# Value projection of an attention and mixture-of-experts kernel in a phase of its own, with seven block products

### What is the reference?

```python
Q = (q @ Wq.T + bq).reshape(bs, sl, H, HD)      # q = layernorm(x), H = 16, HD = 64
K = (k @ Wk.T + bk).reshape(bs, sl, H, HD)      # k = v = ctx_2048
V = (v @ Wv.T + bv).reshape(bs, sl, H, HD)
score = jnp.einsum('bshd,bsgd->bshg', Q, K)
weight = jax.nn.softmax(score, axis=-1)
attn = jnp.einsum('bshg,bsgd->bshd', weight, V).reshape(bs, sl, nf)
x = x + tanh(g_xattn) * (attn @ Wo.T + bo)
# then x + tanh(g_ffn) * (shared expert + top 6 of 64 routed experts)
```

### What was edited?

V of all 16 blocks is computed first, in a phase of its own, and stays in HBM for all tokens; then the attention phase runs with 16 positions a block (Q and K alone). In the value phase a block of 256 tokens, the 1024 inputs and the 1024 outputs are each cut in two halves, and seven products of half blocks (`A11, S2, A12, S3, S1, A22, S4`, each 4 x 3 matmuls of 512 columns) with sums and differences of the inputs and of the weights replace eight. GpSimd forms the sums of the inputs and, once, most of those of the weights; VectorE adds the products up as it empties the banks. The weights of Q and K are loaded and split meanwhile. In the attention phase the positions of the pairs move, the split of the probabilities becomes one instruction per part, a new step on GpSimd (`place_probs`) writes them to their squares by a product with a mask, the attention results are copied by ScalarE alone, and the four pairs of the last block are attended within routing.

```diff
-UNITS = QKC + 4
+UNITS = QKC
-PAIR = [0, 5, 10, 16]
-SUMMED, TURNED, SPLIT, WEIGHED = 1, 2, 3, 5
-PAIR_OWN = (20, 23)
+PAIR = [1, 5, 8, 11]
+SUMMED, TURNED, SPLIT, WEIGHED = 1, 2, 3, 4
+SEVEN = 7
+A11, S2, A12, S3, S1, A22, S4 = range(SEVEN)
+HALF = KC // 2
...
+def value_phase(nc, sem, at, shared, ctx_t, w_qkv, b_v, v_dram):
...
+    def sync_program(sp, ahead):
...
+        for i in range(NBLK):
+            if i >= 1 and i + 1 < NBLK:
+                sp.wait_ge(sums_made, 4 * i)
+                sp.wait_ge(xo_lo_made, SEVEN * (i - 1) + A22 + 1)
+                load_ctx(i + 1, slice(0, KC), c_par_landed[(i + 1) % 2])
+            for m in weights_at(i):
+                load_w(m)
+            if i >= 1:
+                store(i - 1, C12)
+            ahead(i)
+            for which in (C11, C22, C21):
+                store(i, which)
+        store(NBLK - 1, C12)
...
+    def gpsimd_program(pool, ahead):
...
+        for i in range(NBLK):
+            if i >= 1:
+                split_v(i - 1, C12)
+            if i + 1 < NBLK:
+                add_up(i + 1, (S1, S3, S2, S4))
+            ahead(i)
+            for which in (C11, C22, C21):
+                split_v(i, which)
+                if which == C11:
+                    move_u3(i)
+        split_v(NBLK - 1, C12)
...
+    def scalar_program(act, ahead):
+        def split_x(i, j):
+            ready(act, i, j)
+            act.wait_ge(multiplied, max(SEVEN * (i - 1) + j + 1, 0))
+            act.activation(xo_hi[:, j], source(i, j), ACT.Copy).then_inc(xo_hi_made, 1)
...
+        for i in range(NBLK):
+            for j in range(SEVEN):
+                if i + 1 < NBLK:
+                    split_x(i + 1, j)
+                if j == 0 and i >= 1:
+                    split_v(i - 1, C12)
+                if j == 3:
+                    split_v(i, C11)
+                if j == 5:
+                    split_v(i, C22)
+                if j == 6:
+                    split_v(i, C21)
+                for s, m in zip((1, 4), weights_at(i)):
+                    if s == j:
+                        split_w(m)
...
+    def vector_program(dve, ahead):
...
+        for i in range(NBLK):
+            for j in range(SEVEN):
+                if (i, j) not in ((0, A11), (0, S2)):
+                    after(i, j)
+                if i + 1 < NBLK:
+                    split_x(i + 1, j)
...
+    def tensor_program(pe):
+        def product(i, j):
+            pe.wait_ge(xo_lo_made, SEVEN * i + j + 1)
...
+            for k in range(HALF):
...
+                pe.matmul(out, ch, wh, start=(k == 0), stop=False)
+                pe.matmul(out, ch, wl, start=False, stop=False)
+                last = pe.matmul(out, cl, wh, start=False, stop=(k == HALF - 1))
+            last.then_inc(multiplied, 1)
...
+        def place_probs(a, i):
+
+            pool.wait_ge(probs_lo_made, a.times(NP, i + 1))
+            pool.sem_inc(apart, 1)
+
+            pool.wait_ge(attn_made, a.times(2 * NP, 2 * (i - 1)))
+            pool.sem_inc(apart, 1)
+            pool.tensor_tensor(
+                probs_t[:, i % 2].rearrange("p y g (k c) -> p (y g) k c", c=SQ),
+                sc_w[:, i % 2].rearrange("p y g c -> p (y g) c").unsqueeze(2).broadcast_to([P, 2 * GROUPS, P // SQ, SQ]),
+                own_square[:].unsqueeze(1).broadcast_to([P, 2 * GROUPS, P // SQ, SQ]), ALU.mult
+            ).then_inc(probs_placed, 1)
...
         def split_probs(a, i):
-            for k in range(P // SQ):
-                dve.wait_ge(probs_hi_made, a.times(NP * P // SQ, i * (P // SQ) + k + 1))
-                hi, lo = (square(probs_t, k)[:, i % 2, w, :, k * SQ:(k + 1) * SQ] for w in range(2))
-                last = dve.tensor_tensor(lo, square(sc_t, k)[:, i % 2], hi, ALU.subtract)
-            last.then_inc(probs_lo_made, 1)
+            dve.wait_ge(probs_hi_made, a.times(NP, i + 1))
+            dve.tensor_tensor(sc_w[:, i % 2, 1], sc_t[:, i % 2], sc_w[:, i % 2, 0], ALU.subtract
+                              ).then_inc(probs_lo_made, 1)
...
         def weigh(a, i):
-            pe.wait_ge(probs_lo_made, a.times(NP, i + 1))
+            pe.wait_ge(probs_placed, a.times(NP, i + 1))
...
+        def step(b, attend, more):
+            for n in range(UNITS):
+                project(b, n)
                 if attend:
                     for i in due(n, WEIGHED):
                         weigh(b.plus(-1), i)
                     for i in due(n, 0):
                         scores(b.plus(-1), i)
...
-    v_dram = nc.dram_tensor("v_dram", [BLK, 2 * D], F16, kind="Internal").ap()
+    v_dram = nc.dram_tensor("v_dram", [N, 2 * D], F16, kind="Internal").ap()
```

More of the change, by code:

```diff
@@ L96 @@
 SQ = 32
-PAIR = [0, 5, 10, 16]
-SUMMED, TURNED, SPLIT, WEIGHED = 1, 2, 3, 5
-PAIR_OWN = (20, 23)
[L100 to L108, removed]
+PAIR = [1, 5, 8, 11]
+SUMMED, TURNED, SPLIT, WEIGHED = 1, 2, 3, 4
+PEELED_END = 4
+WO_SPLIT = 8
+X_AT = {"stats": (3, 4), "norm": (5, 6), "hi": (7, 9), "lo": (8, 10), "turn": (9, 11)}
+EARLY_JOBS = 5
+JOBS_OF = {NBLK - 4: (0, 1), NBLK - 3: (2, 3), NBLK - 2: (4,)}
+JOB_AT = (4, 10)
+SEVEN = 7
+A11, S2, A12, S3, S1, A22, S4 = range(SEVEN)
+HALF = KC // 2
+OUTS = 4
+C11, C22, C21, C12 = range(OUTS)
+OUT_AT = {C11: (0, 0), C22: (1, 1), C21: (1, 0), C12: (0, 1)}
+W_SLOTS = 6
+VW_PARTS = 4 * HALF
+X_IN, X_STATS, CT_SPLIT = 10, 12, 14
+X_SPLIT = (14, 15)
 def due(n, lag):
     return [i for i, s in enumerate(PAIR) if s + lag == n]
[L116 to L128, removed]
 def freed(b, j):
-    if opening(b) and j < QKC:
-        return max(j - OPEN_BANKS + 1, 0)
     if j >= BANKS:
@@ L138, in freed, with tile_at @@
     return b.times(UNITS, last + 1 - UNITS)
[L141 to L163, removed]
-    return [slots.index(n)] if n in slots else []
+def tile_at(job, n):
+    slots = X_AT[job]
+    return [slots.index(n)] if n in slots else []
@@ new lines, in attention_phase, with small @@
+    sc = at(215712, "sc", [P, 2, GROUPS, SQ], F32)
+    sc_t = at(217760, "sc_t", [P, 2, GROUPS, SQ], F32)
+    sc_w = at(219808, "sc_w", [P, 2, 2, GROUPS, SQ], F16)
+    attn = at(221856, "attn", [P, 2, 2, KC, SQ], F32)
+    by_square = at(123552, "by_square", [P, P // SQ, SQ], F32)[:]
+    place_at = [225952]
+    def small(name, shape):
+        where = place_at[0]
+        place_at[0] = (where + prod(shape[1:]) * BYTES[F32] + 31) // 32 * 32
+        return at(where, name, shape, F32)
+    bias = small("bias", [P, 2 * KC])
@@ L228, in attention_phase @@
+    stats = small("stats", [P, 2, 2, 6])
+    moments = small("moments", [P, 2, 2])
+    veps = small("veps", [P, 2])
+    rstd = small("rstd", [P, 2])
+    power = small("power", [P, 1])
+    neg_max = small("neg_max", [P, 2, GROUPS])
+    sums = small("sums", [P, 2, GROUPS])
+    rsums = small("rsums", [P, 2, GROUPS])
+    mask = small("mask", [P, SQ])
+    own_square = at(226560, "own_square", [P, P // SQ, SQ], F16)
     with ExitStack() as banks:
@@ L289, in attention_phase @@
     attn_stored = [sem(f"attn_stored{i}") for i in range(2)]
[L291 to L300, removed]
@@ L324, in whole_chunk @@
[L324 to L342, removed]
@@ new lines, in attention_phase, with bank, kept, square @@
+    valued, *value = value_phase(nc, sem, at, shared, ctx_t, w_qkv, b_v, v_dram)
+    wo_landed = valued["w_landed"][:4]
+    stage_wo = [x_in[:, i] for i in range(2)] + [
+        c_in[:, i * 4:(i + 1) * 4, :].rearrange("p k t -> p (k t)") for i in range(2)]
+    def bank(n):
+        return proj_ps[n % BANKS][:, 0:BLK]
+    def kept(n, half, odd):
+        return whole[half * HD:(half + 1) * HD, n % WHOLE, odd, :]
+    def square(of, k):
+        return of[k * SQ:(k + 1) * SQ]
+    def whole_chunk(n):
+        return whole[:, n % WHOLE].rearrange("p h t -> p t h")
@@ new lines, in part_of_qk, with is_static, steps @@
+    def part_of_qk(i, b, n):
+        head = 2 * (n % KC)
+        return qk[i][:, b.base % 2, n // KC, :, head:head + 2]
+    def is_static(b, n):
+        return b.register is None and b.base == n
+    def steps(eng, step):
+        step(Step(0), False, True)
+        step(Step(1), True, True)
+        with eng.Fori(0, (NBLK - 2 - PEELED_END) // 2) as j:
+            for r in range(2):
+                step(Step(2 + r, j, 2), True, True)
+        for b in range(NBLK - PEELED_END, NBLK):
+            step(Step(b), True, b + 1 < NBLK)
@@ new lines, in sync_program, with load_x, turn, load_ctx @@
+    def sync_program(sp, early, job):
+        def load_x(b):
+            sp.wait_ge(x_lo_made, b.times(2))
+            sp.sem_inc(apart, 1)
+            if is_static(b, 0):
+                sp.wait_ge(valued["w_lo_made"], VW_PARTS + QKC)
+            sp.dma_start(x_in[:], x[bass.ds(b.times(BLK), BLK), :].rearrange("(a p) d -> p a d", p=P)
+                         ).then_inc(x_landed, 16)
+        def turn(b, t):
+            sp.wait_ge(x_lo_made, b.times(2, t + 1))
+            sp.sem_inc(apart, 1)
+            if not is_static(b, 0):
```

(234 more changed lines are left out.)

906 lines of the change are left out of this document (431 added, 475 removed).

### What does the profiler show before the change?

The page is one execution under the profiler, slowest core; times in us unless marked ns, Lnnn a source line. Parts: engine busy times, 40 slices in busy tenths (PEclk is TensorE's granted clock), DMA queues, the critical chain, the costliest instruction groups (busy, mean ns, idle before and its releaser), DMA issues.

```text
span 2973.6 us, 79599 instructions
## 1 busy us (share of the span) xinstructions
PE 2915.4 (98%) x29648; PEld 1794.1 (60%) x29648; DVE 2226.1 (75%) x3818; ACT 1357.6 (46%) x2201; POOL 1459.5 (49%) x1326
## 2 busy tenths in 40 slices
PE   7999999999999998999999999999999999999997
PEld 6777777777777774666666474444444444444443
DVE  7777777777777778888888866777777777777774
ACT  7444444444444454111111115555555555555553
POOL 4222222222222214555555665777777777777774
PEclk9999999999999999999999999999999999999999
DMA  6333343333333336544544557899999999999996
GB/s 236 94 96 91 100 105 101 86 90 86 87 90 87 89 107 193 146 137 132 141 138 131 150 159 210 241 260 260 249 250 266 250 257 270 264 269 278 265 272 130
DMA packets 371550, 510.04 MB, mean 172 GB/s; under 512 B 234446, under 2 KB 267214, under 8 KB 363168
## 3 DMA queue, kind: packets, MB, share of 16 engines
q1 hardware_dynamic: 291488, 305.97, 33.8%
q0 software_dynamic: 79872, 201.48, 28.8%
HBM read 340.27 MB, written 201.79 MB: 182 GB/s over the span
## 4 chain that ended last, share of the span: by engine, by line
PE 93%; DVE 3%; issue 2%; POOL 1%; DMA 1%; ACT 0%; POOLq 0%; SPq 0%; DVEq 0%; ACTq 0%
PE proj_ps L924 7%; PE proj_ps L926 7%; PE proj_ps L925 7%; PE eturn_ps L2241 5%; PE v_ps L2252 4%; PE g_ps L2252 4%; PE edown_ps L2269 4%; PE edown_ps L2271 4%; PE v_ps L2254 4%; PE edown_ps L2270 4%; PE v_ps L2253 4%; PE g_ps L2254 4%; PE g_ps L2253 4%; PE proj_ps L970 4%; PE proj_ps L972 3%; PE proj_ps L971 3%
## 5 line engine op out<-in xcount | busy, mean ns | idle before, releaser
L2023 POOL DMA_INDIRECT out<-outs,target x252 | 398.9, 1583 | 219.3 <-ACT outs L2120 162.3
L2142 DVE TENSOR_TENSOR ext_lo<-eturn_ps,ext_hi 128x1024 f16<-128x1024 f32 x254 | 310.6, 1223 | 200.5 <-ACT ext_hi L2077 200.5
L1990 POOL DMA_INDIRECT rows<-rows_dram,index x256 | 392.0, 1531 | 118.2 <-POOL index L1986 59.6
L2077 ACT ACTIVATE ext_hi<-eturn_ps 128x1024 f16<-128x1024 f32 x254 | 260.1, 1024 | 145.5 <-PE eturn_ps L2241 145.1
L924 PE MATMUL proj_ps<-ct_hi,wk_wv_hi 128*128 128x256 f16 x1008 | 275.6, 273 | 9.4 <-DVE wk_wv_lo L765 9.4
L924 PE MATMUL proj_ps<-xt,wq_wo_hi 128*128 128x256 f16 x1008 | 275.3, 273 | 1.9 <-DVE whole L739 1.1
L2120 ACT ACTIVATE outs<-edown_ps,weight 128x512 f32<-128x512 f32 x252 | 173.3, 688 | 226.0 <-PE edown_ps L2271 221.5
L925 PE MATMUL proj_ps<-ct_lo,wk_wv_hi 128*128 128x256 f16 x1008 | 275.5, 273 | 0.0
L926 PE MATMUL proj_ps<-ct_hi,wk_wv_lo 128*128 128x256 f16 x1008 | 275.4, 273 | 0.0
L926 PE MATMUL proj_ps<-xt,wq_wo_lo 128*128 128x256 f16 x1008 | 275.1, 273 | 0.0
L925 PE MATMUL proj_ps<-xt,wq_wo_hi 128*128 128x256 f16 x1008 | 275.0, 273 | 0.0
(11 more groups left out here) (255 smaller groups left out, 7808.2 us busy)
## 6 DMA issues: line engine op xcount, KB each, us to landing
ew_in<-w_up SPq DMA_DIRECT2D x64, 1024.0 KB
ew_in<-w_down SPq DMA_DIRECT2D x64, 512.0 KB
x_in<-x SPq DMA_DIRECT2D x16, 1024.0 KB, 5.8
v_dram<-vt SPq DMA_DIRECT2D x64, 256.0 KB, 2.1
late<-v_dram SPq DMA_DIRECT2D x32, 512.0 KB, 7.4
attn_dram<-attn SPq DMA_DIRECT2D x64, 256.0 KB, 2.0
a_in<-attn_dram SPq DMA_DIRECT2D x32, 512.0 KB, 4.3
rx_in<-x SPq DMA_DIRECT2D x32, 512.0 KB, 4.5
```

The source lines that it names most:

```text
L1990: pool.indirect_dma_start(out=rows[par][:, k, :], out_offset=None, in_=rows_dram, in_offset=bass.IndirectOffsetOnAxis(ap=index[:, par, k:k ...
L2023: pool.indirect_dma_start(out=out, out_offset=bass.IndirectOffsetOnAxis(ap=target[:, k:k + 1], axis=0), in_=outs_of(e)[:, k, :], in_offset ...
L2077: act.activation(by_half(xt_hi, e, k), turned_ps(e, k).rearrange("p h k t -> p k h t"), ACT.Copy).then_inc(xt_hi_made, 1)
L2142: dve.tensor_tensor(by_half(xt_lo, e, k), turned_ps(e, k).rearrange("p h k t -> p k h t"), by_half(xt_hi, e, k), ALU.subtract).then_inc(xt ...
```

### What were the times without the change?

| | us |
|---|---|
| median of 3 runs (lowest, highest) | 2979.26 (2976.93, 2988.28) |
| span of the profiled execution | 2973.6 |
| TensorE busy in it | 2915.4 (98%) |
| VectorE busy | 2226.1 (75%) |
| GpSimd busy | 1459.5 (49%) |
| ScalarE busy | 1357.6 (46%) |

### What was predicted before the run?

TensorE was taken to set the pace in the attention phase. Terms: -41 (products) + 175 (placing waits) + 15 (context load) + 10 (opening), about +155; with placing somewhat shorter +145, so 3125 us, range 2965 to 3190.

### Faster or slower?

The kernel now needs 14.6% more time.

| | before | after |
|---|---|---|
| median, us | 2983.77 | 3414.11 |
| lowest to highest of 4 runs | 2976.93 to 2988.45 | 3412.21 to 3419.08 |
| ratio after to before (95% interval) | | 1.1457 (1.1431 to 1.1482) |
| span of the profiled execution | 2973.6 | 3412.0 |

The account below looks back on a forecast made before the run.

Parts of the forecast that it names:

- TensorE's wait for the placing: Attention phase: weighing is ready about 6.0 us after unit s+3, TensorE arrives earlier and waits 11.6 us in each of 15 blocks: 175 us.
- The saved products: V's matmuls: 328 us leave the sixteen blocks and sixteen times 84 matmuls, 287 us, come back, worth 41 us.
- the 1.7 us ahead of it: Attention phase, before the placing: VectorE empties the bank (2 x 0.36), then 0.46 and about as much for the split.
- The value phase's load behind the stores: Value phase: context load issued behind the previous block's stores, nearly 19 us a block where TensorE needs 17.9: 15 to 50 us.
- The opening: Start of value phase: weights of seven products made before block 0 can end, about 20 us of idle TensorE against 9.4 before.
- The other side: Attention phase: placing with 16-bit operands takes under 1.5 us, TensorE hardly waits, about 2955 us; chance of faster 0.18.

### Why was the prediction wrong?

It forecast 3125 us, slower, in a range of 2965 to 3190; measured were 3414 us. The direction and the largest term, TensorE's wait for the placing, were forecast. But that wait, the value phase and its opening were put too low, and two costs were put at nothing: the slow clock behind the waits (95 us) and routing (39 us). The sum was 159 us where the profiled executions differ by 438.

**The main cause.** TensorE, which runs in order, waits before nearly every weighing of the values for GpSimd's new placing of the probabilities: 237 us in the attention phase, and 95 us more because its clock is low behind the waits. The second figure: TensorE was busy for 885.1 us in the attention phase of the changed kernel, at a granted clock of 0.87, and for 789.9 us, at 0.99, with practically the same matmuls in the kernel with one unit more of lag, earlier context loads and no placing, where few waits were left. With one unit more between scores and weighing alone, and GpSimd doing the same work, the waits fell from 237 to 80 us, TensorE's busy time from 885 to 805, and the kernel took 3177 us. The same edit on top of earlier context loads took it from 3348 to 3104 us. That is the proof by one edit.

**The saved products.** Seven products in place of eight were put at 41 us for TensorE. With the context asked for earlier, the value phase went at 18.2 us a block, near the 17.9 that its matmuls need, so nearly all of the saving per block is there. It is not seen in the end: the phase has an opening of its own.

**The waits for the placing were put at 175 us and were 237.** The duration was right: 4.07 us from a row of the same size, 4.08 measured, so nothing was there to take off for a shorter one. (With the 1.7 us ahead of it that is 5.8 us, where the sum used 6.0.) The step that failed is when the placing begins. The prediction let it begin when the low part is made, and forgot what stands ahead of it in GpSimd's queue. In one block, the four waits were 6.6, 2.5, 3.8 and 3.4 us where 3.4, 2.4, 2.4 and 3.4 were forecast; the first pair stood behind two steps of the next block's layer norm, which waited for VectorE for 2.2 us while the probabilities lay ready. Over the 14 blocks with a next block to normalise the first wait was 6.9 us on average, and that alone is about 49 of the 62 us missed; in the last block, where no such steps stand ahead, it was 3.3 us.

**The clock was left out: 95 us.** After a wait of 6.5 us the granted clock was 0.50, 1.2 GHz, for the next 5.4 us. The prediction priced each wait once. The Trainium skill ("TensorE: Matmul & The Clock Gate", section "HAM oscillation — how this bites in real kernels") tells of a kernel in which a wait that comes back with every tile brings the half clock back with every tile. The trace agrees: the attention phase, full of such waits, ran at 0.87, and at 0.99 once most of them were gone.

**The value phase's load behind the stores was put at 15 to 50 us, with 15 in the sum, and was 67.** A block took 22.4 us, 4.5 above need, 15 times. The loop was found, and its load was sized right (5.8 us; 5.7 and 6.0 measured). Too short was the rest of it: five steps of GpSimd and eleven of ScalarE, 13 us together, were reckoned between a landing and the next issue. In one turn of the loop it was 16.7 us, with nine steps of GpSimd (12.7 us) one behind the other. Asked for ahead of the stores, the context was in time, and the kernel took 3348 us.

**The opening was put at 20 us of idle TensorE and was about 40.** The 20 rested on no row. Block 0 ends near 58 us where 17.9 would do; 29 us of that are waits for weights, and the granted clock there was 0.74. Against the opening before (13 us of waits) that is 27 more, where 10 were reckoned.

**Routing was not thought of: 39 us.** All four pairs of the last block are now attended there. Between 1532 and 1640 us TensorE waits 13 us for the placing and 10 for an attention bank, at a granted clock of 0.84; the first 107 us of routing before had 0.97. How the 39 us divide was read from the trace alone; no run put the pairs back.

Small waits of TensorE in the attention phase come on top: 12 us in which the trace shows nothing that it waited for (before: 0.6), and 3 for a transfer of x. With these sizes the sum is -41 + 237 + 95 + 67 + 27 + 39 + 15 = 439 us, near the 438 measured. That it closes so well is in part luck, as some terms are rough.

**The other side.** That the placing takes under 1.5 us with 16-bit operands, and the time is 2955 us, was ruled out by its duration: 4.08 us with all operands 16 bits wide, against 4.10 for the subtraction of the same size with a 32-bit input.

**What is left open.** With one unit more of lag, the context earlier and no placing on GpSimd, the kernel still took 3052 us, 2.4% above the one before. The value and attention phases then end 35 us later than before, and routing is 37 us longer. Whether the seven products would pay with routing as it was has not been tried.

### What carries over to other kernels?

When a step is added between a result and the in-order engine that needs it, reckon the slack from the moment at which the step can start, with what stands ahead of it in its engine's queue, and give the chain another unit of lag before taking work out of it: one unit was worth 237 us here, the placing taken out 227 with more work for VectorE and ScalarE. Price a wait of TensorE that comes back several times a block higher than it lasts, as the clock can fall too: by four tenths in this kernel (95 us on 237). Ask for the next block's input ahead of this block's stores on a queue that waits in order.

### What did the runs show of the hardware?

A subtraction of VectorE with both inputs in SBUF that began while GpSimd ran its two-input product ended only when that product had: 3.60 us in place of 0.43, and up to 3.82 us, in the run with one unit more of lag. It was so for all 31 of these subtractions in that attention phase that began inside a placing: each ended 0.27 to 0.30 us behind it. With the product taken off GpSimd the longest was 0.65 us. VectorE's emptying of a PSUM bank kept its 0.36 us beside the placing, and its reduction of one SBUF input its 0.42 us. The Trainium skill ("GPSIMD Engine Reference", Key points) says that GpSimd shares its SBUF interfaces with VectorE and contends with instructions "with two SBUF inputs"; the trace agrees, by the numbers just given. A step of 4 us moved to an idle GpSimd is thus not free for VectorE.
